# Where a router's dot products are taken: in the routing stage, or piecewise in the stages ahead of it

### Which function is being tuned?

```python
def _L0_ffn_ref(x, w_router, W_qkv, W_out, g1, g2, W1, W2, W3):
    scores = x @ w_router
    _, idx = jax.lax.top_k(scores, CAP)
    x_sel = jnp.take_along_axis(x, idx[:, :, None], axis=1)
    ...
    x_proc = x_sel + x_attn + x_ff
    return x.at[jnp.arange(Bq)[:, None], idx].set(x_proc)

x = x + _L0_attn_a_ref(_layernorm(x), ...)   # ends in: out @ Wout.T + bout
x = x + _L0_ffn_ref(_layernorm(x), ...)
x = x + _L0_attn_b_ref(_layernorm(x), ...)   # ends in: out @ Wo.T
x = x + _L0_ffn_ref(_layernorm(x), ...)
```

### Which lines change?

The product of each row with w_router is split. The old rows' products are taken by DVE in `prepare_a` and `prepare_b`, four tiles a chunk, into a kept tile `dots`. A 129th column, W times w_router, is added to the projections' weights (made by DVE in `project_a` and, over wo, in `attend_b`), and each chunk's eviction adds that column of the result to `dots`. `route` has no row products any more, starts with 8 filling matmuls in place of 32, and POOL's x + xn goes batch by batch. The layernorm's moments come from the statistics of all rows at once by six DVE operations, in place of one aggregation for each tile. At the seams of attention A, the first two scaled query tiles, the first V tile, the clearing of `acc` and the scaling of `wpost` are done in `prepare_a`, together with a load of the Exp table, and PE runs 18 filling matmuls after the last tile. `vs` holds two batches in place of four.

```diff
+def moments(dve, w, n):
+
+
+    if n:
+        dve.wait_ge(w.step, n)
+    even, odd = w.stats[:, :, 1], w.stats[:, :, 4]
+    dve.tensor_scalar(w.t0[:], odd, 0.5, None, ALU.mult).then_inc(w.step, 1)
+    dve.scalar_tensor_tensor(out=w.t1[:], in0=w.stats[:, :, 2], scalar=D * LN_EPS, in1=w.stats[:, :, 5], op0=ALU.add,
+                             op1=ALU.add).then_inc(w.step, 1)
+    dve.wait_ge(w.step, n + 1)
+    dve.scalar_tensor_tensor(out=w.half[:], in0=even, scalar=0.5, in1=w.t0[:], op0=ALU.mult,
+                             op1=ALU.subtract).then_inc(w.step, 1)
+    dve.scalar_tensor_tensor(out=w.mean[:], in0=even, scalar=0.5, in1=w.t0[:], op0=ALU.mult,
+                             op1=ALU.add).then_inc(w.step, 1)
+    dve.wait_ge(w.step, n + 3)
+    dve.tensor_tensor(w.r0[:], w.half[:], w.half[:], ALU.mult).then_inc(w.step, 1)
+    dve.wait_ge(w.step, n + 5)
+    dve.scalar_tensor_tensor(out=w.ve[:], in0=w.t1[:], scalar=1.0 / D, in1=w.r0[:], op0=ALU.mult,
+                             op1=ALU.add).then_inc(w.ve_ready, 1)
+    return n + 5
...
+                if c in (6, 7):
+                    act.activation(qs[:, c - 6, 0, :], qT[:, 0:SEQ], ACT.Copy,
+                                   scale=wpre[:, c - 6:c - 5]).then_inc(head_made, 1)
+            act.activation(first.warm[:], ident[:, 0:1], ACT.Exp)
...
+                if c == 0:
+                    dve.wait_ge(wr_in, 16)
+                for t in range(4 * c, 4 * c + 4):
+                    if t >= 4:
+                        dve.wait_ge(dotted, t - 3)
+                    dve.scalar_tensor_tensor(out=junk[:, t % 4, :], in0=x[:, t, :], scalar=1.0, in1=fw.wr[:],
+                                             op0=ALU.mult, op1=ALU.mult,
+                                             accum_out=kept.dots[:, t:t + 1]).then_inc(dotted, 1)
+            for g in range(2):
+                dve.wait_ge(head_made, g + 1)
+                dve.scalar_tensor_tensor(out=qs[:, g, 1, :], in0=qT[:, 0:SEQ], scalar=wpre[:, g:g + 1],
+                                         in1=qs[:, g, 0, :], op0=ALU.mult, op1=ALU.subtract)
...
+            pool.memset(fw.zeros[:], 0.0)
+            pool.memset(acc[:], 0.0)
             for c in range(NCH + 1):
+                if c == 6:
+                    pool.wait_ge(wpost_in, 16)
+                    pool.tensor_scalar(wpost[:], wpost[:], 1.0 / PSCALE, 1.0, ALU.mult, ALU.mult)
+                if c == 4:
+                    pool.wait_ge(v_biased, 2)
+                    pool.tensor_scalar(vs[:, 0, 0, :, :], v[:, 0:SEQ].rearrange("p (j d) -> p j d", j=JB), 1.0, 1.0,
+                                       ALU.mult, ALU.mult).then_inc(first_vhi, 1)
...
-                if t == 0:
-                    pe.wait_ge(qlo_made, G + 1)
+                if t == 0 and G >= 2:
+                    pe.wait_ge(qlo_made, G - 1)
...
+            pe.wait_ge(exp_done, TILES_A)
+            spin(pe, fw, score_ps[0][:, 0:CH], 18)
...
-            scale_q(0)
-            scale_q(1)
...
-            low_q(0)
-            low_q(1)
...
-            high_v(0)
             low_v(0, 0)
             low_v(0, 1)
-            pool.memset(acc[:], 0.0).then_inc(cleared, 1)
-            pool.tensor_scalar(wpost[:], wpost[:], 1.0 / PSCALE, 1.0, ALU.mult, ALU.mult).then_inc(wpost_ready, 1)
-            pool.wait_ge(cleared, 1)
-            pool.wait_ge(wpost_ready, 1)
...
+            def dot_weights(h):
+
+                if h == 0:
+                    dve.wait_ge(wo_in, 16 * 2 * TILES)
+                dve.scalar_tensor_tensor(out=junk[:, h, :], in0=wo[:, h, 0:D], scalar=1.0, in1=wr[:], op0=ALU.mult,
+                                         op1=ALU.mult, accum_out=wo[:, h, D:D + 1])
...
                     for k in range(4):
-                        last = pe.matmul(y[m % 2][:, k, :], accT[:, m % 2, k * P:(k + 1) * P], wout[:],
-                                         start=(k == 0), stop=True, skip_group_check=True)
+                        last = pe.matmul(y[m % 2][:, k // 2, k % 2 * (D + 1):(k % 2 + 1) * (D + 1)],
+                                         accT[:, m % 2, k * P:(k + 1) * P], wout[:],
+                                         start=(k % 2 == 0), stop=True, skip_group_check=True)
...
+            dve.wait_ge(w_in, 48)
+            dve.scalar_tensor_tensor(out=junk[:, 0, :], in0=wout[:, 0:D], scalar=1.0, in1=fw.wr[:], op0=ALU.mult,
+                                     op1=ALU.mult, accum_out=wout[:, D:D + 1]).then_inc(col_ready, 1)
+            dve.scalar_tensor_tensor(out=junk[:, 1, :], in0=bout[:], scalar=1.0, in1=fw.wr[:], op0=ALU.mult,
+                                     op1=ALU.mult, accum_out=lift[:, 0:1]).then_inc(lift_ready, 1)
+            dve.wait_ge(lift_ready, 1)
             for c in range(NCH):
+                dve.wait_ge(y_done, c + 1)
+                dots = lstats.dots[:, 4 * c:4 * c + 4].rearrange("p (a b) -> p a b", b=2)
+                dve.scalar_tensor_tensor(out=dots, in0=tiles_of(c % 2)[:, :, :, D], scalar=lift[:, 0:1], in1=dots,
+                                         op0=ALU.add, op1=ALU.add)
                 dve.wait_ge(bias_added, c + 1)
-                dve.wait_ge(y_done, c + 1)
-                dve.tensor_tensor(x[:, 4 * c:4 * c + 4, :], y[c % 2][:], xb[:, 4 * c:4 * c + 4, :],
+                dve.tensor_tensor(x[:, 4 * c:4 * c + 4, :].rearrange("p (a b) d -> p a b d", b=2),
+                                  tiles_of(c % 2)[:, :, :, 0:D],
+                                  xb[:, 4 * c:4 * c + 4, :].rearrange("p (a b) d -> p a b d", b=2),
                                   ALU.add).then_inc(y_read, 1)
                 if c >= 1:
                     dve.wait_ge(y_read, c)
                     tile_stats(dve, lstats, x, taken, c - 1)
...
-            add_eps(dve, ln)
+            first = moments(dve, ln, 0)
             dve.tensor_reduce(wsum[:], wr[:], AX.X, ALU.add, negate=True).then_inc(summed, 1)
-            done = invert_root(dve, ln, 0)
-            dve.scalar_tensor_tensor(out=shift[:], in0=ln.mv[:, :, 0], scalar=-1.0, in1=ln.rstd[:], op0=ALU.mult,
+            done = invert_root(dve, ln, first)
+            dve.scalar_tensor_tensor(out=shift[:], in0=ln.mean[:], scalar=-1.0, in1=ln.rstd[:], op0=ALU.mult,
                                      op1=ALU.mult).then_inc(shift_ready, 1)
-            for t in range(NT):
-                dve.scalar_tensor_tensor(out=junk_slot(D), in0=x[:, t, :], scalar=1.0, in1=wr[:], op0=ALU.mult,
-                                         op1=ALU.mult, accum_out=raw[:, t:t + 1]).then_inc(junked, 1)
-            dve.wait_ge(junked, NT)
             dve.wait_ge(summed, 1)
-            dve.scalar_tensor_tensor(out=centred[:], in0=ln.mv[:, :, 0], scalar=wsum[:, 0:1], in1=raw[:], op0=ALU.mult,
+            dve.scalar_tensor_tensor(out=centred[:], in0=ln.mean[:], scalar=wsum[:, 0:1], in1=lstats.dots[:], op0=ALU.mult,
...
-            pool.wait_ge(ln.normed, NT)
-            pool.wait_ge(score_ready, 1)
-            pool.tensor_tensor(xh[:], x[:], xn[:], ALU.add)
+            for b in range(NB):
+                own = slice(b * TPB, (b + 1) * TPB)
+                pool.wait_ge(ln.normed, TPB * (b + 1))
+                pool.tensor_tensor(xh[:, own, :], x[:, own, :], xn[:, own, :], ALU.add)
...
-            spin(pe, w, spare, 32)
+            spin(pe, w, spare, 8)
...
-            add_eps(dve, ln)
-            invert_root(dve, ln, 0)
+            invert_root(dve, ln, moments(dve, ln, 0))
...
                 if c + 2 < NCH:
                     normalise(dve, ln, x, range(4 * c + 8, 4 * c + 12))
+                for t in range(4 * c, 4 * c + 4):
+                    if t >= 4:
+                        dve.wait_ge(dotted, t - 3)
+                    dve.scalar_tensor_tensor(out=junk[:, t % 4, :], in0=x[:, t, :], scalar=1.0, in1=fw.wr[:],
+                                             op0=ALU.mult, op1=ALU.mult,
+                                             accum_out=lstats.dots[:, t:t + 1]).then_inc(dotted, 1)
...
-                        last = pe.matmul(y[c % 2][:, t, 0:D], oT[rows, u, :], wo[rows, h, :], start=h == 0,
+                        last = pe.matmul(y[c % 2][:, t, 0:D + 1], oT[rows, u, :], wo[rows, h, :], start=h == 0,
...
+                dots = lstats.dots[:, 4 * c:4 * c + 4]
+                dve.tensor_tensor(dots, y[c % 2][:, :, D], dots, ALU.add)
```

More of the change, by code:

```diff
@@ L76, in tile_stats @@
     last.then_inc(taken, 1)
[L79 to L83, removed]
 class LnWork:
     def __init__(self, st, stack, tag, xn, kept):
-        self.stats, self.mv = kept.stats, kept.mv
+        self.stats = kept.stats
+        self.mean = st.sb(stack, tag + "_mean", [P, NT])
         self.ve = st.sb(stack, tag + "_ve", [P, NT])
-        self.sd = st.sb(stack, tag + "_sd", [P, NT])
+        self.sd, self.half = st.sb(stack, tag + "_sd", [P, NT]), st.sb(stack, tag + "_half", [P, NT])
         self.r0 = st.sb(stack, tag + "_r0", [P, NT])
@@ L110, in gather_stats @@
     last.then_inc(w.step, 1)
```

(64 more changed lines are left out.)

47 lines of the change are left out of this document (16 added, 31 removed).

### What does the profiler show before the change?

One profiled execution on the slowest core, in us unless ns is written; L12 is line 12 of the kernel. 1 busy time (PEld: TensorE's weight loads), 2 busy tenths in 40 slices (PEclk: granted clock), 3 DMA queues, 4 the chain that ended last, 5 costly groups with the idle time before them and its releaser, 6 DMA issues. The chain is left out here.

```text
span 2225.9 us, 62041 instructions
## 1 busy us (share of the span) xinstructions
PE 2086.6 (94%) x24854; PEld 1428.7 (64%) x24854; DVE 1905.7 (86%) x2598; ACT 1736.1 (78%) x3088; POOL 876.3 (39%) x958
## 2 busy tenths in 40 slices
PE   6799999999999999999999999978779999999977
PEld 4467776777677777767777767665535555655654
DVE  6899998999999999999999999958677788878684
ACT  3789998999899999989999999943357777777623
POOL 4332332332323323223323233244007777777640
PEclk9999999999999999999999999988989999999988
DMA  3799999999999999999999999970041111111001
GB/s 103 117 199 191 195 196 185 197 194 193 193 191 198 195 192 194 196 192 193 196 195 193 192 194 193 196 136 1 19 154 31 31 31 31 31 31 31 20 1 38
DMA packets 1097038, 303.78 MB, mean 136 GB/s; under 512 B 1070256, under 2 KB 1090096, under 8 KB 1096496
## 3 DMA queue, kind: packets, MB, share of 16 engines
q1 hardware_dynamic: 1095888, 299.36, 77.3%
q10 hardware_dynamic: 864, 0.47, 0.1%
HBM read 20.83 MB, written 10.49 MB: 14 GB/s over the span
## 5 line engine op out<-in xcount | busy, mean ns | idle before, releaser
L456 DVE SCALAR_TENSOR_TENSOR a_parts<-a_probs,a_parts 128x1024 f16<-128x1024 f32 x512 | 659.2, 1287 | 81.3 <-ACT a_parts L408 80.3
L367 PE MATMUL a_out_ps<-a_vs,a_pT 128*128 128x128 f16 x4096 | 713.5, 219 | 3.8 <-DMA a_pT<-a_parts 3.8
L369 PE MATMUL a_out_ps<-a_vs,a_pT 128*128 128x128 f16 x4096 | 713.5, 219 | 0.0
L371 PE MATMUL a_out_ps<-a_vs,a_pT 128*128 128x128 f16 x4096 | 713.5, 219 | 0.0
L400 ACT ACTIVATE a_probs<-a_score_ps,a_negmax 128x1024 f32<-128x1024 f32 x512 | 570.8, 1115 | 94.1 <-DVE a_negmax L450 86.4
L450 DVE TENSOR_REDUCE a_negmax<-a_score_ps 128x1 f32<-128x1024 f32 x512 | 621.5, 1214 | 9.9 <-PE a_score_ps L353 7.6
L510 POOL TENSOR_TENSOR a_weighed<-a_own_out,wpost 128x256 f32<-128x256 f32 x256 | 246.7, 964 | 965.3 <-DVE a_parts L456 959.7
L408 ACT ACTIVATE a_parts<-a_probs 128x1024 f16<-128x1024 f32 x512 | 540.0, 1055 | 34.0 <-DMA a_pT<-a_parts 32.5
L367 PEld LDWEIGHTS a_out_ps<-a_vs,a_pT 128*128 128x128 f16 x4096 | 401.3, 98 | 63.5 <-ACT a_own_out L418 3.1
L369 PEld LDWEIGHTS a_out_ps<-a_vs,a_pT 128*128 128x128 f16 x4096 | 401.2, 98 | 59.4
L349 PE MATMUL a_score_ps<-kh,a_qs 128*128 128x512 f16 x1024 | 390.1, 381 | 44.2 <-ACT a_probs L400 35.3
(11 more groups left out here) (233 smaller groups left out, 2234.7 us busy)
## 6 DMA issues: line engine op xcount, KB each, us to landing
a_pT<-a_parts SPq DMA_TRANSPOSE x512, 5.1
b_qs<-q_parts SPq DMA_DIRECT2D x96, 64.0 KB, 1.9
b_ks<-k_parts SPq DMA_DIRECT2D x96, 64.0 KB, 1.9
q_parts<-b_parts SPq DMA_DIRECT2D x32, 128.0 KB, 1.9
k_parts<-b_parts SPq DMA_DIRECT2D x32, 128.0 KB, 1.8
x<-x_dram SPq DMA_DIRECT2D x4, 512.0 KB, 7.5
a_rope<-rope_dram SPq DMA_DIRECT2D x1, 2048.0 KB, 11.7
out_dram<-x SPq DMA_DIRECT2D x4, 512.0 KB, 5.4
```

The costliest lines, as they stand in the source:

```text
L367: pe.matmul(out[:, 0:D], hi, vs[:, b, 0, j, :], start=j == 0, stop=False, skip_group_check=True)
L369: pe.matmul(out[:, 0:D], hi, vs[:, b, 1, j, :], start=False, stop=False, skip_group_check=True)
L371: last = pe.matmul(out[:, 0:D], lo, vs[:, b, 0, j, :], start=False, stop=j == JB - 1, skip_group_check=True)
L456: dve.scalar_tensor_tensor(out=parts[:, T % RING_P, 1, :], in0=probs[:, T % RING_P, :], scalar=PSCALE, in1=parts[:, T % RING_P, 0, :], op0 ...
```

### How long did it take before?

| | |
|---|---|
| time, median of 3 runs | 2229.25 us (2225.32 to 2232.22) |
| profiled execution, its own time | 2227.8 us |
| its span in the trace | 2225.9 us |
| granted TensorE clock, mean | 0.979 |
| PE busy | 2086.6 us (94%) |
| DVE busy | 1905.7 us (86%) |
| ACT busy | 1736.1 us (78%) |
| POOL busy | 876.3 us (39%) |

### What did the forecast say?

The prediction took DVE to bound the routings, with attention nearly all of the kernel. Its terms, -19 + 2 + 1 + 1 - 1 - 2 - 1 = -19 us, gave 2210 us, 8 times in 10 between 2202 and 2219 us.

### Faster or slower?

The edit saved 0.6% of the run time.

The kernel after took 2215.4 us (median of 7 runs, 2213.09 to 2220.82), the kernel before 2229.7 us in the same session (7 runs, 2225.32 to 2233.27): ratio 0.994, 95% interval 0.9927 to 0.9953. It is faster by 14.3 us; 19 us were forecast.

The account below looks back on a forecast made before the run.

Parts of the forecast that it names:

- The routing's saving: Both routings: row products and accumulator reads, 6.9 + 2.6 = 9.5 us each, leave DVE, the bound; -19 us in all.
- That all behind DVE moves with it: In the routings: ranks, one-hot tiles and picking matmuls follow DVE, ACT's normed tiles are done in time, so the whole 9.5 us is saved.
- The preparation of attention A: Stage before attention A: the row products returning there fall in DVE's waits, +1 us.
- the moments: First layernorm: its moments save 2.2 us less six small operations, about -1 us; later layernorms 0.
- the seam: Start of attention A: PE waits 7.9 us for scaled queries; only -2 us counted, as DVE still makes both low parts.
- The preparation of attention B: Stage before attention B: 9.5 us of products over 8 chunks mostly fit DVE's 12.9 us of idling; +2 us allowed.
- attention's steady loops: Attention, nearly all of the kernel: the change was said to leave its steady loops alone.
- Projection B and the 129th column: The 129th columns and their small additions were to cost +1 us.
- The seam behind attention A: End of attention A: filling matmuls keep the clock up for the projection but may outlast the tail; -1 us.

### Why was the prediction right in its direction and range, and wrong in several of its terms?

**What decided the time.** The 32 row products of each routing (a row of x times w_router) left DVE's chain, and both routings shortened, by 7.0 and 7.3 us from the layernorm's shift to the selected rows. This needed three edits together: the products out of the routing, 8 filling matmuls (matmuls on zeros at the stage's start) in place of 32, and POOL's sum x + xn batch by batch. No smaller set that was tried sufficed. With only the products taken out of the kernel before (a column of x in their place, so that other tokens are picked), it took 3.6 us less (ratio 0.9984), because TensorE first worked off 32 filling matmuls, 9.5 us. With the products out and 8 filling matmuls it took as long as before (1.0009), because POOL's one sum of 8.8 us held back the one-hot tiles, and with them TensorE and DVE, which then waited 4.8 and 6.1 us. With the products out, 8 filling matmuls and the sum in four parts it took 12.4 us less (0.9951), close to the whole change's 0.994. The other way round, the kernel after with nothing but 32 filling matmuls put back was as slow as before (2224.65 us, 1.0005). The other two edits with the products left in were not run, but the trace of the kernel before leaves them next to nothing: its filling matmuls ended 0.4 us after the score, and its comparisons took 28.5 us in the first routing, as they did after the change.

**The routing's saving was mis-sized.** The forecast said 9.5 us a routing, the busy time of the products plus that of their accumulator reads, 6.9 + 2.6 us. They overlap, as the kernel before shows on DVE, in order of time:

```profile
1504.37 0.28 DVE L945 SCALAR_TENSOR_TENSOR f_junk<-x,fw_wr 128x128 f32<-128x128 f32 x1
1504.58 0.08 DVE L945 DVE_READ_ACCUMULATOR f_junk<-x,fw_wr 128x1 f32 x1
1504.58 0.29 DVE L945 SCALAR_TENSOR_TENSOR f_junk<-x,fw_wr 128x128 f32<-128x128 f32 x1
1504.79 0.08 DVE L945 DVE_READ_ACCUMULATOR f_junk<-x,fw_wr 128x1 f32 x1
```

A product starts every 0.21 to 0.22 us while its own row says 0.285 us and the read's 0.081 us, so 32 take 6.9 us. From the shift to the score it was 7.32 us before and 0.39 us after. The term was -19 us and measured -14.3 us. The read runs under the next product and adds nothing.

**That all behind DVE moves with it.** This was said of ranks, one-hot tiles and picking matmuls, with only ACT's tiles checked. It came true, but only because the change also cut the filling matmuls and the POOL sum. The forecast named neither as a condition. With the filling matmuls left at 32 the changed kernel gained nothing, and with the sum left in one piece the kernel before gained nothing from the other two edits.

**The preparation of attention A failed as a step.** The forecast said the products would fall in DVE's waits, +1 us, the moments give -1 us and the seam -2 us. The moments did: the first normed tile came 1.45 us earlier. The seam at the start of attention A did too: from the last low K part to the first row maximum it was 4.14 us instead of 6.62 us. But the last low part of K (the f16 remainder of its f16 high part), the last thing that POOL makes there for the scores, came 5.45 us later, so that the work between grew by 6.9 us where +1 us stood, and the first row maximum came 2.97 us later. DVE's free time was reckoned with the price of a product while POOL is idle, and in this stage POOL is not. A product took 0.28 us with POOL idle, 1.37 us when it met POOL's 1.27 us sum, and 1.96 us when it met the scaling of `wpost`. Part of the loss is the change's own moving of POOL work into this stage: the two of the eight chunks in which POOL also makes the first V tile's high part and scales `wpost` took 6.95 and 6.85 us instead of the usual 5.17 us, 3.5 us in sum. No run left that work where it was. Twice the scratch slots changed nothing in that (1.37 us with eight slots as with four), and a wait that kept POOL's sum for K behind the products brought the second product of the first three chunks to 0.28 us, while in later chunks products took up to 1.35 us beside the sum for Q, which had moved onto them. Which side loses depends on who comes first: POOL's low K part beside DVE's low query part took 2.06 us, alone 1.16 us. The rotary products, which take one input from PSUM, ran beside the same POOL sums in their usual 0.74 us.

The Trainium skill, page "SBUF — State Buffer", section "Who interferes with whom", states that a VectorE instruction with two SBUF inputs contends with a GpSimd instruction that reads SBUF, that one with at most one SBUF input, outside the two-port modes, does not, that the shared port pair is an exclusive lock, and that the order of issue decides which of the two blocks. This case's trace agrees, with 1.37 against 0.28 us, in both directions, and also in the exemption, with the rotary products' 0.74 us.

**The preparation of attention B.** Forecast +2 us; measured 0.0 us, with DVE's wait ahead of its low parts down from 12.9 to 7.8 us. POOL has no work in that stage. The same products had two costs.

**Attention B was not in the forecast's sum at all and cost 5.1 us.** The forecast held that the change leaves attention's steady loops alone. Its loop turns every 27.37 us for 16 row maxima, in both kernels after the first 16, except where the eight products over wo stand (they make the 129th column of that weight): there DVE took 1.24 us for each beside POOL's sums, and row maxima, scores and exponentials shifted by 0.55 us each, 4.4 us together. From its first to its last row maximum attention B took 439.6 to 439.8 us in four traces with the products in the loop and 434.8 to 435.0 us in four without the change. With the products moved into the projection it took 435.4 us: the 4.4 us went and 0.7 us remained, which fell in the first 16 row maxima, where the load of wo now lies; that this load causes them was not tried.

**Projection B and the 129th column.** +1 us for both was forecast; projection B's matmuls took 16.2 us instead of 14.57 us. That is the clock, not the column. The kernel after with a single other edit, eight scratch slots in the preparation of attention A, has the same column and took 14.57 us. The kernel after, in this stretch: its length, busy time and instructions of PE, its weight loads, DVE, ACT and POOL, then the granted clock, DMA share and GB/s:

```profile
2101.20:2118.20 17.00, 16.20 (x512) 16.01 (x512) 10.72 (x41) 1.44 (x2) 0.00 (x0) 0.90 0.02 4
```

and the kernel with eight scratch slots:

```profile
2100.40:2115.80 15.40, 14.57 (x512) 14.40 (x512) 10.74 (x41) 1.46 (x2) 0.00 (x0) 1.00 0.02 4
```

With the full clock, 2.4 GHz, granted throughout, the matmuls with 129 columns took the 14.57 us that they took with 128. In the kernel after the granted clock of 0.90 over 17.0 us amounts to 3.4 us at the half clock, 1.2 GHz. Of the five traces with the change, four show 16.2 us here; of the four without it, none does. Why the clock fell there is open.

**The seam behind attention A.** Forecast -1 us; measured -1.9 us from the last sum into `acc` to the shift. The granted clock in the 17 us around projection A rose from 0.81 to 1.00, and its last matmul came 2.1 us nearer to the first, while the stage started 0.6 us later behind the 18 filling matmuls. With 32 filling matmuls in the routing instead of 8 this was the same. In all five traces with the 18 filling matmuls the clock here was 1.00, in the four without them 0.80 to 0.90; but attention A was changed in other ways too, and no run left out only these matmuls.

**What stays open.** Attention A took 3.7 us less, and nothing forecast it. In five traces with the changed attention A it took 1405.9 to 1411.1 us, mean 1408.0; in four with the old one 1411.0 to 1413.2 us, mean 1412.0. Three stretches of its 512 row maxima hold most of the 4 us: the first 32 took 82.1 to 83.0 us against 83.3 to 84.1 us, those from 96 to 128 87.6 to 88.4 us against 88.9 to 89.1 us, and those from 160 to 192 87.2 to 88.0 us against 88.4 to 89.0 us. In each of them all five lie below all four, so the gain is hardly chance. Its cause is open; two things that the change did there are that the stage's own first work moved ahead of it and that `vs` holds two batches. In the kernel after, the stage's late start was made up in this way by its 190th row maximum: the first two stretches of the table together are -0.8 us.

**How near the number came was in part luck.** By the profiled executions, the steps that came dearer than forecast did so by 15.4 us: the routings 4.7 us, everything ahead of attention A 5.0 us, attention B 5.1 us, projection B 0.6 us. Against them, 8.7 us came off where none or less was forecast: attention A 3.7 us, the ends of the feed-forwards 2.1 us, the preparation of attention B 2.0 us, the seam behind attention A 0.9 us. The attention A and feed-forward parts had no term in the forecast's sum, and without them the forecast would have been 12 us off instead of 7, by these executions.

### What carries over to other kernels?

Work taken off a chain pays only as far as the next engine's queue is empty when the result comes: look up, for every engine that reads it, what stands in its program ahead of that read (filling matmuls, one big sum) and when that ends. Where the old waits end together, they have to be cut together, or a trial of one of them shows nothing. And an elementwise product of two SBUF tiles that met a POOL instruction here lasted about as long as that instruction (1.37 us beside a sum of 1.27 us, 1.96 us beside a scaling of 2.03 us) instead of 0.28 us, so small products belong in a stage where POOL has nothing to do.

### What did the runs show of the hardware?

- A DVE product with an accumulator output (128x128, both inputs in SBUF) starts every 0.21 to 0.22 us in a row, though its record says 0.285 us and that of the read 0.081 us.
- The same product took 1.37 us beside a POOL sum of 1.27 us, 1.24 us beside one in attention B, 1.96 us beside POOL's scaling; the delayed one is shown as busy, not as waiting, so no view of waits names it. Its mean (659 ns against 285) does.
- 32 filling matmuls of 512 columns lasted 8.4 to 9.9 us at a routing's start, with a granted clock of 0.84 and 0.71 in them; at 1.2 GHz they started 0.43 us apart, at 2.4 GHz 0.22 us. Eight took 2.5 to 3.6 us.
